# Square roots of six tiles move into the stages that finish them, and three kinds of stage wait for their first operand alone

### Which function is being tuned?

```
x = x + tanh(g_xattn[0]) * latent_attention(layernorm(x), ctx)
x = x + tanh(g_ffn[0])   * experts_0(layernorm(x))            # top 2 of 16, and shared
x = x + tanh(g_xattn[1]) * heads_attention(layernorm(x), ctx)
x = x + tanh(g_ffn[1])   * experts_1(layernorm(x))            # top 4 of 16, and shared
x = x + tanh(g_xattn[2]) * recurrence(layernorm(x), ctx)      # inner layernorm, gamma, beta
x = x + tanh(g_ffn[2])   * experts_2(layernorm(x))            # top 6 of 16, and shared
x = x + tanh(g_xattn[3]) * cached_attention(layernorm(x), ctx)
x = x + tanh(g_ffn[3])   * ternary_ffn(layernorm(x))

layernorm(x) = (x - mean(x)) / sqrt(var(x) + 1e-5)            # no scale or shift of its own
recurrence: summary = mean over time of (states @ W_out.T + b_out); layernorm(Z + summary) * gamma + beta
ternary_ffn: weights become s * clip(round(w / s), -1, 1), with s = mean(abs(w)) of each matrix
```

### Which lines change?

It does four things.

- Each stage that finishes a part ends with `roots` (ScalarE takes the square roots of the first six tiles once six tiles are aggregated) and `inverses` (VectorE takes their reciprocals). The normalisation stage that follows takes root and reciprocal of the seventh tile alone, and waits for them ahead of that tile only. This holds for the stages after the latent attention, the heads attention, the three combine stages, the recurrence and the cached attention.
- In the combine stage of layer 1 the load of `w_in` gets a semaphore of its own, TensorE's two small products for the recurrence come one piece later and wait for `w_in` alone and for the other five loads, and GpSimd makes `select` and scales `beta` and `gamma` there, where the recurrence stage did it before.
- In the cached attention each of the four weight matrices has a semaphore of its own, and TensorE waits for each ahead of its first use.
- In the ternary part GpSimd makes the first two comparisons during the normalisation stage, and TensorE waits for the gate's ternary matrix and for the up matrix apart.

```diff
-        self.stats_done = s.sems(stage, "measured")[0]
+        self.stats_done, self.mv_done, self.sd_done = s.sems(stage, "measured", "aggregated", "early_sd_done")
...
-        dve.bn_aggr(s.mv[:, b, :], s.stats[:, b, :])
...
+        dve.bn_aggr(s.mv[:, b, :], s.stats[:, b, :]).then_inc(self.mv_done, 1)
+
+    def roots(self, act, before=0):
+        s = self.s
+        act.wait_ge(self.mv_done, before + TILES - 1)
+        act.activation(s.sd[:, 0:TILES - 1], s.mv[:, 0:TILES - 1, 1], ACT.Sqrt, bias=s.eps[0:P, :]).then_inc(self.sd_done, 1)
+
+    def inverses(self, dve):
+        s = self.s
+        dve.wait_ge(self.sd_done, 1)
+        dve.reciprocal(s.rstd[:, 0:TILES - 1], s.sd[:, 0:TILES - 1])
...
-            dve.wait_ge(sd_done, 1)
-            dve.reciprocal(s.rstd[:, :], s.sd[:, :]).then_inc(rstd_done, 1)
-            dve.wait_ge(rstd_done, 1)
             for b in range(TILES):
+                if b == TILES - 1:
+                    dve.wait_ge(sd_done, 1)
+                    dve.reciprocal(s.rstd[:, b:b + 1], s.sd[:, b:b + 1]).then_inc(rstd_done, 1)
+                    dve.wait_ge(rstd_done, 1)
                 dve.tensor_scalar(s.xn[:, b, :], s.x[:, b, :], s.mv[:, b, 0:1], s.rstd[:, b:b + 1],
                                   ALU.subtract, ALU.mult).then_inc(norm_done, 1)
...
-            act.activation(s.sd[:, :], s.mv[:, :, 1], ACT.Sqrt, bias=s.eps[0:P, :]).then_inc(sd_done, 1)
+            last = slice(TILES - 1, TILES)
+            act.activation(s.sd[:, last], s.mv[:, last, 1], ACT.Sqrt, bias=s.eps[0:P, :]).then_inc(sd_done, 1)
...
-        loads = ((self.w_in[:, :, :], d["l2_w_inT"].rearrange("(k p) n -> p k n", p=128)),
-                 (self.b_in[:, :], d["l2_b_in"]),
+        sp.dma_start(self.w_in[:, :, :], d["l2_w_inT"].rearrange("(k p) n -> p k n", p=128)).then_inc(self.w_in_loaded, 16)
+        loads = ((self.b_in[:, :], d["l2_b_in"]),
...
+    def prepare(self, pool):
+
+        s = self.s
+        pool.tensor_copy(s.select[:, :, :], s.ident[0:B, 0:B].unsqueeze(2).to_broadcast([B, B, TOK]))
+        pool.wait_ge(self.loaded, 5 * 16)
+        for vector in (s.beta, s.gamma):
+            pool.tensor_scalar(vector[:, :], vector[:, :], s.tanh_g[0:P, 2:3], None, ALU.mult)
+
     def state_product(self, pe):
         s = self.s
-        pe.wait_ge(self.loaded, 6 * 16)
+        pe.wait_ge(self.w_in_loaded, 16)
...
         s = self.s
+        pe.wait_ge(self.loaded, 5 * 16)
...
-        dve.wait_ge(self.loaded, 6 * 16)
+        dve.wait_ge(self.loaded, 5 * 16)
...
+            if state:
+                state.prepare(pool)
...
-                if state and q == 1:
+                if state and q == 2:
                     state.state_product(pe)
-                if state and q == 3:
+                if state and q == 4:
                     state.rows_product(pe)
...
+            of.roots(act)
...
+                if state and q == 5:
+                    state.copy_rows(dve)
...
-                if state and q == 2:
+                if state and q == 3:
                     state.copy_state(dve)
-                if state and q == 4:
-                    state.copy_rows(dve)
...
-        select = sb("select", [B, B, TOK])
...
-        own_rstd = sb("own_rstd", [P, TILES])
+        rstd = sb("rstd", [P, TILES])
+        mv = sb("mv", [P, TILES, 2])
...
-            pool.tensor_copy(select[:, :, :], s.ident[0:B, 0:B].unsqueeze(2).to_broadcast([B, B, TOK])).then_inc(selected, 1)
-            for vector in (s.beta, s.gamma):
-                pool.tensor_scalar(vector[:, :], vector[:, :], s.tanh_g[0:P, 2:3], None, ALU.mult).then_inc(scaled, 1)
-            pool.wait_ge(scaled, 2)
...
-            pe.wait_ge(selected, 1)
+            select = s.select[:, :, :].rearrange("r b t -> r (b t)")
...
-            act.activation(s.sd[:, :], s.mv[:, :, 1], ACT.Sqrt, bias=s.eps[0:P, :]).then_inc(sd_done, 1)
-            act.wait_ge(x_scaled, 2)
+            last = slice(TILES - 1, TILES)
+            act.activation(s.sd[:, last], s.mv[:, last, 1], ACT.Sqrt, bias=s.eps[0:P, :]).then_inc(sd_done, 1)
+            act.wait_ge(x_scaled, 3)
...
                     act.activation(s.xn[:, n, :], s.x[:, n, :], ACT.Identity, bias=own_shift[:, n:n + 1],
-                                   scale=own_rstd[:, n:n + 1]).then_inc(x_normed, 1)
+                                   scale=s.rstd[:, n:n + 1]).then_inc(x_normed, 1)
...
+            of.roots(act)
...
             dve.wait_ge(sd_done, 1)
-            dve.reciprocal(own_rstd[:, :], s.sd[:, :]).then_inc(x_scaled, 1)
+            dve.reciprocal(s.rstd[:, last], s.sd[:, last]).then_inc(x_scaled, 1)
...
-        for dst, n in zip(self.matrices, "qkvo"):
-            sp.dma_start(dst[:, :, :], d[f"l3_w_{n}T"].rearrange("(k p) n -> p k n", p=128)).then_inc(self.loaded, 16)
+        for dst, n, loaded in zip(self.matrices, "qkvo", self.loaded):
+            sp.dma_start(dst[:, :, :], d[f"l3_w_{n}T"].rearrange("(k p) n -> p k n", p=128)).then_inc(loaded, 16)
...
-            pe.wait_ge(w.loaded, 64)
+            q_loaded, k_loaded, wv_loaded, wo_loaded = w.loaded
             for i in range(QK):
                 m, h = (i // 2) % KD, i % 2
+                if i % (2 * KD) == 0:
+                    pe.wait_ge(k_loaded if i else q_loaded, 16)
...
+            pe.wait_ge(wv_loaded, 16)
...
+            pe.wait_ge(wo_loaded, 16)
...
+            of.roots(act)
...
+            of.inverses(dve)
...
+    def make(self, pool, i):
+        c, m = i // 3, i % 3
+        t = self.t
+        if m == 0:
+            pool.wait_ge(t.loaded[c % RAWS], 16 * (c // RAWS + 1))
+        if i >= 2:
+            pool.wait_ge(self.tern_done, i - 1)
+        pool.tensor_scalar(self.rows[:, i % 2, :], t.raw[:, c % RAWS, m, :], t.half[:, 3 + m:4 + m], None,
+                           ALU.is_lt).then_inc(self.done, 1)
...
-            for i in range(3 * L3_CHUNKS):
-                c, m = i // 3, i % 3
-                if m == 0:
-                    pool.wait_ge(t.loaded[c % RAWS], 16 * (c // RAWS + 1))
-                if i >= 2:
-                    pool.wait_ge(tern_done, i - 1)
-
-                pool.tensor_scalar(below[:, i % 2, :], t.raw[:, c % RAWS, m, :], t.half[:, 3 + m:4 + m], None,
-                                   ALU.is_lt).then_inc(below_done, 1)
+            for i in range(2, 3 * L3_CHUNKS):
+                less.make(pool, i)
...
-                pe.wait_ge(tern_done, 3 * c + 2)
...
                 for m, done in ((0, g_done), (1, u_done)):
+                    pe.wait_ge(tern_done, 3 * c + m + 1)
...
-                measured_layernorm_stage(nc, s, "ln7", beside=lambda sp: [t.load(sp, d, c) for c in range(RAWS)])
-                ternary_ffn_stage(nc, s, d, t)
+                less = Below(nc, own, s, t)
+                measured_layernorm_stage(nc, s, "ln7", beside=lambda sp: [t.load(sp, d, c) for c in range(RAWS)],
+                                         beside_pool=lambda pool: [less.make(pool, i) for i in range(2)])
+                ternary_ffn_stage(nc, s, d, t, less)
```

More of the change, by code:

```diff
@@ L135, in recurrence_vectors @@
             for n, rows in (("state_rows", B), ("gamma", P), ("beta", P)))
+        self.select = ctx.enter_context(self.nc.sbuf_tensor("select", [B, B, TOK], F32))
     def sems(self, stage, *names):
@@ L291, in aggregate, with measured_layernorm_stage @@
             dve.wait_ge(self.stats_done, count)
-        dve.bn_aggr(s.mv[:, b, :], s.stats[:, b, :])
-def measured_layernorm_stage(nc, s, name, beside=None, gate_loaded=None):
+        dve.bn_aggr(s.mv[:, b, :], s.stats[:, b, :]).then_inc(self.mv_done, 1)
[7 more added lines that the diff above has]
+        dve.reciprocal(s.rstd[:, 0:TILES - 1], s.sd[:, 0:TILES - 1])
+def measured_layernorm_stage(nc, s, name, beside=None, gate_loaded=None, beside_pool=None):
     with ExitStack() as ctx:
@@ L310, in _ @@
                 beside(sp)
+        if beside_pool:
+            @block.gpsimd
+            def _(pool):
+                beside_pool(pool)
         @block.vector
         def _(dve):
-            dve.wait_ge(sd_done, 1)
-            dve.reciprocal(s.rstd[:, :], s.sd[:, :]).then_inc(rstd_done, 1)
-            dve.wait_ge(rstd_done, 1)
             for b in range(TILES):
+                if b == TILES - 1:
+                    dve.wait_ge(sd_done, 1)
+                    dve.reciprocal(s.rstd[:, b:b + 1], s.sd[:, b:b + 1]).then_inc(rstd_done, 1)
+                    dve.wait_ge(rstd_done, 1)
                 dve.tensor_scalar(s.xn[:, b, :], s.x[:, b, :], s.mv[:, b, 0:1], s.rstd[:, b:b + 1],
@@ L849, in __init__ @@
         self.s, self.d = s, d
-        self.loaded, self.state_done, self.state_copied, self.rows_done, self.rows_copied = s.sems(
-            "l2a", "loaded", "state_done", "state_copied", "rows_done", "rows_copied")
+        self.w_in_loaded, self.loaded, self.state_done, self.state_copied, self.rows_done, self.rows_copied = s.sems(
```

(62 more changed lines are left out.)

### What does the profiler show before the change?

The page is one execution under the profiler, slowest core; times in us unless marked ns, Lnnn a source line. Parts: engine busy times, 40 slices in busy tenths (PEclk is TensorE's granted clock), DMA queues, the critical chain, the costliest instruction groups (busy, mean ns, idle before and its releaser), DMA issues. The chain is left out here.

```text
span 2489.5 us, 33488 instructions
## 1 busy us (share of the span) xinstructions
PE 2293.0 (92%) x9625; PEld 1374.3 (55%) x9626; DVE 985.5 (40%) x2515; ACT 712.7 (29%) x1666; POOL 371.7 (15%) x513
## 2 busy tenths in 40 slices
PE   7899999988888899998999998699999999789898
PEld 4444444444555566666455654255566555346587
DVE  5645455443334333345522223771222222602275
ACT  2445353630110566665011110211111110151221
POOL 6100000001122100000011114401111112500062
PEclk9999999998999999999999998799999999899999
DMA  9401010032774100002355654043444452551220
GB/s 344 121 1 35 0 35 0 0 115 71 247 235 132 30 18 10 10 14 69 115 178 190 203 164 161 26 161 107 135 145 159 146 166 81 177 190 41 88 89 30
DMA packets 169969, 263.71 MB, mean 106 GB/s; under 512 B 13135, under 2 KB 106703, under 8 KB 169374
## 3 DMA queue, kind: packets, MB, share of 16 engines
q1 hardware_dynamic: 139869, 186.06, 23.0%
q0 software_dynamic: 15040, 49.30, 6.7%
q10 hardware_dynamic: 14976, 27.27, 2.9%
HBM read 212.78 MB, written 49.81 MB: 105 GB/s over the span
## 5 line engine op out<-in xcount | busy, mean ns | idle before, releaser
L1175 PE MATMUL bank<-f2r_wd,f2b_hT 128*128 (+1 forms) x300 | 137.2, 593 | 1.4 <-DVE f2b_hT L1279 1.4
L1156 PE MATMUL bank<-f2r_wg,f2b_xT 128*128 x400 | 129.2, 467 | 2.0 <-issue 2.0
L1156 PE MATMUL bank<-f2r_wu,f2b_xT 128*128 x400 | 126.7, 459 | 0.0
L1266 DVE TENSOR_TENSOR f2b_h<-bank,f2b_acted 128x352 f32<-128x352 f32 x50 | 26.2, 524 | 202.7 <-PE bank L1156 202.7
L1613 PE MATMUL bank<-l0a_vo,l0a_zT 128*128 128x512 f32 x224 | 101.5, 596 | 3.2 <-DVE l0a_zT L1776 3.2
L1156 PEld LDWEIGHTS bank<-f2r_wu,f2b_xT 128*128 128x128 f32 x400 | 76.3, 191 | 42.6 <-issue 0.5
L1677 ACT ACTIVATE l0a_p<-l0a_p,l0a_low 112x375 f32<-112x375 f32 x128 | 77.2, 607 | 77.5 <-DVE l0a_low L1767 76.4
L1757 DVE CUSTOM_DVE_ANT_0 l0a_p<-bank,xn 112x375 f32<-112x375 f32 x128 | 70.3, 549 | 67.5 <-PE bank L1585 35.7
L1583 PE MATMUL bank<-l_kvcT,xnT 128*112 128x375 f32 x256 | 92.3, 482 | 5.0 <-ACT xnT L1706 5.0
L1951 PEld LDWEIGHTS bank<-l1w_v,ctxT 128*125 128x125 f32 x768 | 88.7, 188 | 8.4 <-issue 0.6
L2515 POOL TENSOR_SCALAR f_below<-l_raw,l_half 128x512 f32<-128x512 f32 x33 | 58.3, 1781 | 233.6 <-POOLq L300 200.0
(11 more groups left out here) (408 smaller groups left out, 4347.8 us busy)
## 6 DMA issues: line engine op xcount, KB each, us to landing
slot_rows<-zeros SPq DMA_DIRECT2D x2, 7424.0 KB, 38.0
slot_rows<-f2b_y ACTq DMA_DIRECT2D x50, 256.0 KB, 3.5
f1r_wg<-in_l_wg SPq DMA_DIRECT2D x16, 704.0 KB, 4.3
f1r_wu<-in_l_wu SPq DMA_DIRECT2D x16, 704.0 KB, 5.8
f2r_wg<-in_l_wg SPq DMA_DIRECT2D x16, 704.0 KB, 4.3
f2r_wu<-in_l_wu SPq DMA_DIRECT2D x16, 704.0 KB, 5.7
xn<-in_l_w_ffn SPq DMA_DIRECT2D x11, 768.0 KB, 4.4
l_raw<-in_l_w_ffn SPq DMA_DIRECT2D x11, 768.0 KB, 4.5
```

What stands on the lines that cost most here:

```text
L1156: mm = pe.matmul(bank[:, 0:width], xT[:, v, k, :], w[:, bass.ds(at, 1), k, :].rearrange("p o f -> p (o f)"), start=(k == 0), stop=(k == KD ...
L1175: mm = pe.matmul(bank_y[v][:, :], hT[0:fn, v, c, :], wd[0:fn, bass.ds(at, 1), c, :].rearrange("p o f -> p (o f)"), start=(c == 0), stop=(c ...
```

### How long did it take before?

| what | value |
|---|---|
| median of three runs | 2488.05 us (2482.48 to 2490.73) |
| the profiled execution's own time | 2491.34 us |
| its span in the trace | 2489.5 us |
| mean granted clock of TensorE, share of full speed | 0.965 |
| TensorE (PE) busy | 2293.0 us, 92% of the span |
| VectorE (DVE) busy | 985.5 us, 40% |
| ScalarE (ACT) busy | 712.7 us, 29% |
| GpSimd (POOL) busy | 371.7 us, 15% |
| HBM traffic | 105 GB/s over the span |

### What was expected?

TensorE, busy 92% of the span, was taken to bound the kernel, leaving wins only where it stands still. Roots 8.3, cached attention 7, layer 1's combine 6, ternary 2.3 and recurrence 0.5 us made 24 us: 2464 us, range 2455 to 2474.

### Did it help?

Change in run time: -1.2%.

| | before | after |
|---|---|---|
| median | 2489.39 us (four runs, 2482.48 to 2494.59) | 2457.36 us (four runs, 2455.48 to 2462.96) |
| ratio after to before | | 0.9879, 95% interval 0.9863 to 0.9895 |
| profiled execution, own time and span | 2491.34 us, 2489.5 us | 2462.96 us, 2461.2 us |
| mean granted clock of TensorE | 0.965 | 0.968 |

A forecast was written before the change was run, and what follows sets the result against it.

The forecast's parts named there:

- Layer 1's combine: Layer 1's combine stage: the 4.99 us wait for `beta` goes and the next eight matmuls may run faster, 6 us.
- The cached attention: Cached attention: TensorE's 8.12 us wait for the last matrix shrinks, as the first lands before the transposes end, 7 us.
- The roots: Joints between stages: table load, root and reciprocal leave the path, a short reciprocal joins the stage before; together 8.3 us.
- The four plain joints: After latent attention, layer 0's combine, heads attention and cached attention: 1.6 us each from the early roots, 6.4 us.
- The joint after layer 2's combine: After layer 2's combine: table load and root fall behind three late tiles, so only 0.2 us is won.
- the recurrence's start and behind it: Joints at the recurrence and after it: about 1.3 us, with the seventh root still in front, and 0.4 us.
- Scaling and `select` moved off the recurrence stage: Recurrence stage: taking the scaling and `select` off it wins 0.5 us.
- The early ternary comparisons: Ternary stage: its first matmul comes about 2.3 us earlier, since its comparison is ready.
- The way to slower: Whole kernel: denser work lowers TensorE's granted clock; one per cent less costs 25 us; chance of slower 0.02.

### Why was the prediction right, and where it was too small?

The change was forecast at 2464 us, 24 us faster, and it measured 2457.36 us, about 30 us faster (ratio 0.9879). The direction and the main mechanism held: time in which TensorE stood still was won. What the forecast left out is that a standstill also slows the matmuls behind it; it took the change to win only where TensorE stands still. Part of the closeness is luck: three terms were too small by 6.4 us together (counted at 21.3 us, 27.7 us in the trace), and two terms of 2.8 us together did not come. The main cause is that TensorE no longer stands still for loads in two stages: with both load waits put back as they were, and everything else of the change kept, the kernel took 2479.31 us, so 22 us of the 30 us (give or take 5 us) hang on them; by the trace of that kernel it is 19.1 us.

- **Layer 1's combine, counted at 6 us, won 9.5 us** (54.62 to 45.12 us from its first shared to its first down matmul). This is the term that was mis-sized. The forecast took the wait of 4.99 us and 1 us for faster matmuls behind it. It read the 32 small matmuls of the state product, 6.99 us, as work that stays; in fact they ran at a granted clock of 0.50 after the wait, and without it they take 3.63 us at 1.00. The eight matmuls behind them went from 5.90 to 4.95 us. So 5 us are idle time and 4.3 us are clock. In the wait itself the granted clock was 1.00 in the first 2.4 us and 0.73 in the next 2.5 us, and 0.50 behind it. That standing still is what costs the clock was shown by giving TensorE matmuls that nothing reads during the wait: in an otherwise unchanged kernel before, the product then took 3.63 us as well, at 1.00, and the kernel took 0.9972 of its time. With fewer of them, 2.72 us of the wait were left and the product took 6.99 us. A standstill is not the only thing that costs clock: the eight matmuls behind the product ran at 0.64 in the kernel after, with no wait ahead, and what caused that is open. The win of this stage came from the later place of the product: with all six loads waited for at that later place, the stage took 45.13 us and no wait stood ahead of the product, so the semaphore for `w_in` alone was not needed in that run. The sentence of the Trainium skill on this, "the default state is throttled, and activity releases the throttle" (TensorE: Matmul & The Clock Gate, the section Part 1: The HAM clock gate), agrees with the query matmuls of the cached attention before: the first ran at a granted clock of 0.53 for 4.5 us, the next at 1.00.
- **The cached attention, counted at 7 us, won 8.5 us**: 6.4 us from the first transpose to the first query matmul, and 2.1 us in the 64 query matmuls (26.25 to 24.13 us), again clock: after 8.12 us of standing still they began at half clock, which the forecast had not counted. The first matrix lands 5.6 us after its issue, before the transposes end, as was forecast.
- **The roots, counted at 8.3 us, won 9.7 us** by the trace, and with all roots put back at the start the kernel took 2466.47 us, 10 us of the win gone. The four plain joints were counted at 1.6 us and won 1.71 to 1.76 us. The joint after layer 2's combine, where three tiles are aggregated at the very end, was counted at 0.2 us because table load and root would fall behind them; it won 1.3 us. The step that failed is the place of the table load, which was taken to stand behind those tiles: it waited for nothing, ran as soon as ScalarE had finished its last activation, and was over before the tiles came (in layer 1's combine it ran at 1541.65, the root at 1561.40). At the recurrence's start and behind it 0.9 and 0.46 us were won where 1.3 and 0.4 us were counted; at the start VectorE's first addition now waits 1.39 us for TensorE's product of the summary rows. The Trainium skill (ScalarE: Activation LUTs, What ACT_TABLE_LOAD costs) gives 1283 ns for the load, as this trace does, and a drain of about 1380 ns besides; in the kernel before, the root followed 0.01 us behind the load, and in layer 1's combine after, the load began 0.02 us behind an activation, so no drain shows on either side of it, and a joint won 1.7 us and not 2.7 us.
- **Scaling and `select` moved off the recurrence stage, counted at 0.5 us, show no win of their own.** With the roots put back and these two left where the change has them, the recurrence took 34.07 us from the last aggregation ahead of it to the first transpose behind it, and 33.73 us in the kernel before. With the roots early it took 30.8 to 32.0 us in four kernels. So the recurrence as a whole won 1.8 to 2.9 us, and the ledger, which has 1.4 us of it at its two ends, does not hold the rest.
- **The early ternary comparisons, counted at 2.3 us, won nothing.** Inside the ternary stage they save 2.4 us (5.82 us from its start to its first activation, 8.26 us before), as was counted. But in the normalisation stage they wait for the weights to land and hold the end of the block by 2.8 us. Put back alone, they took the stretch from the last aggregation to that activation from 14.12 to 13.76 us. The 1.1 us that the pair of traces shows there are transposes that ran faster, 3.59 us for 4.96 us, and they are lost again by the end of the kernel. TensorE's separate waits for the two ternary matrices won nothing either: with the comparisons back, the stage took the same 8.26 us to its first activation as before.
- **The way to slower did not come.** The mean granted clock rose from 0.965 to 0.968 (0.970 to 0.971 in the other timed runs). The work did get denser, but fewer stretches of standing still went with more clock, not less: in the timed runs it was 0.964 to 0.966 before and 0.969 to 0.972 with the two waits filled by matmuls that nothing reads.

Single profiles scatter, and the granted clock scatters with them. In layer 0, where nothing but the roots differs, the stretch from the first shared down matmul to the first transpose of the routed blocks took 30.93 us before and 34.17 us after, with a granted clock of 0.89 and 0.81 in the 45 us around it, and the first joint's win was gone there. In the profile of a kernel whose code up to layer 1 is that of before, the second normalisation came at 815.38 us and not at 819.18 us. And the code of the kernel after took 286.95 us from the first transpose behind the latent attention to the first behind layer 0's combine in its own profile, at a mean granted clock of 0.92, and 277.39 us, at 0.94, in the profile of the kernel that differs only in layer 1's combine. What moves the clock there is open. So 3 to 4 us in one place of one profile, and up to 10 us over a layer, prove nothing; the ratio over the runs does, and a stretch whose time repeats from kernel to kernel.

### What carries over to other kernels?

Price a wait of TensorE at its idle time plus what the matmuls behind it lose: look at the granted clock of the stretch after the wait, and take what ran there at 0.5 to need about half its time without the wait (6.99 us became 3.63 us), above all small matmuls that seem cheap. Here a load wait was taken away by moving the consumer behind work that was ready; check whether the place alone does it before adding semaphores. Before moving work into an earlier block, ask what it waits for itself: all engines meet at the end of a block, and the two comparisons that waited for a load held it by 2.8 us.

### What did the runs show of the hardware that was not expected?

- The 32 small matmuls took 6.99 us at half clock behind a wait of 4.99 us, and 3.63 us without it. A rest of 2.72 us had the same effect, behind matmuls that had run without a break from 1499.89 to 1516.66 us, while a rest of 0.95 us in another stage had none.
- With no rest at all, the eight matmuls behind the 32 small ones ran at a granted clock of 0.64 and took 4.95 us, in two kernels, and 3.23 us at 1.00 in the kernel whose waits were filled.
- The table load of an activation ran 19.8 us ahead of it, ahead of its wait for a semaphore. It took 1.28 us, with 0.02 us between the activation ahead of it and its start.
- The same six loads, issued in the same order, let the product begin 15.7 us after the first issue in one profile and 18 us after it in another, beside GpSimd's row gathers.
- More matmuls made the kernel faster: 22 matmuls that nothing reads, placed in two waits, gave 0.9972 of before.
